# A graph network's setup: one load counter split in two, and the preparation of later layers' weights moved behind the setup

**Profile.** How to read it: one execution, slowest core, us unless ns; L and a number is a source line. 1 busy time by engine, 2 the same in 40 slices (tenths; PEclk the granted TensorE clock), 3 DMA queues, 4 the chain that set the end, 5 groups by cost and what they waited for, 6 DMA issues and landing times. The chain is left out here.

```text
span 6222.7 us, 96271 instructions
## 1 busy us (share of the span) xinstructions
PE 4490.0 (72%) x20660; PEld 2917.7 (47%) x20660; DVE 4827.7 (78%) x8346; ACT 2742.5 (44%) x4592; POOL 4169.2 (67%) x4380
## 2 busy tenths in 40 slices
PE   2577777647777774788888668888884777777597
PEld 1455545435555552454445334544443545454354
DVE  4788888648888885799999759999992999999601
ACT  1477777637777774233333323333331333333200
POOL 3777777567777774777777577777764777777400
PEclk9788888758888885899998879899985888888798
DMA  6666666446666662777776567777762777777576
GB/s 227 146 171 166 171 167 174 131 109 168 168 173 168 172 169 71 167 186 185 185 185 179 133 142 185 183 187 183 184 162 63 201 197 197 196 197 196 156 246 211
DMA packets 1543471, 1066.91 MB, mean 171 GB/s; under 512 B 746803, under 2 KB 1360185, under 8 KB 1543345
## 3 DMA queue, kind: packets, MB, share of 16 engines
q1 hardware_dynamic: 1061660, 592.99, 34.7%
q0 software_dynamic: 140192, 282.81, 20.2%
q10 hardware_dynamic: 341492, 189.66, 10.2%
HBM read 686.65 MB, written 463.12 MB: 185 GB/s over the span
## 5 line engine op out<-in xcount | busy, mean ns | idle before, releaser
L573 POOL DMA_INDIRECT rows<-table,ix x4080 | 3881.4, 951 | 1248.9 <-issue 1214.6
L599 PEld LDWEIGHTS ps<-cst,rows 128*128 128x128 f32 x4896 | 753.1, 227 | 494.8 <-issue 494.8
L834 ACT ACTIVATE rows<-ps 128x512 f32<-128x512 f32 x1020 | 607.1, 595 | 840.0 <-PE ps L651 816.6
L817 ACT ACTIVATE arg<-dl 128x512 f32<-128x512 f32 x510 | 319.5, 626 | 1472.0 <-DVE dl L765 1426.6
L723 DVE TENSOR_TENSOR_SCAN ex<-fl,ex,ps 128x512 f32<-128x512 bf16 x510 | 648.3, 1271 | 364.3 <-PE ps L608 363.2
L599 PE MATMUL ps<-cst,rows 128*128 128x128 f32 x4896 | 831.4, 322 | 0.0
L758 DVE TENSOR_TENSOR_SCAN Nx<-ps,Nx,fl 128x512 f32<-128x512 f32 x510 | 649.0, 1273 | 0.0
L798 DVE TENSOR_TENSOR_SCAN num<-ps,num,pv 128x512 f32<-128x512 f32 x510 | 648.4, 1271 | 0.0
L792 DVE TENSOR_TENSOR_SCAN den<-ps,den,wt 128x512 f32<-128x512 f32 x510 | 640.0, 1255 | 0.0
L597 PE MATMUL ps<-cst,rows 128*128 128x128 f32 x1632 | 318.6, 355 | 433.8 <-DMA rows<-table,ix 427.3
L651 PE MATMUL ps<-cst,num 128*128 128x128 f32 x2040 | 557.5, 289 | 0.0
(11 more groups left out here) (272 smaller groups left out, 7862.4 us busy)
## 6 DMA issues: line engine op xcount, KB each, us to landing
ends<-rows ACTq DMA_DIRECT2D x612, 256.0 KB
fl<-flags SPq DMA_DIRECT2D x1020, 128.0 KB
xd<-spread SPq DMA_DIRECT2D x1020, 128.0 KB
counts<-M SPq DMA_DIRECT2D x610, 200.0 KB
ends<-rows SPq DMA_DIRECT2D x408, 256.0 KB
rows<-table,ix POOLq DMA_INDIRECT x4080
TT<-counts SPq DMA_DIRECT2D x12, 3200.0 KB, 11.0
rows<-counts SPq DMA_DIRECT2D x12, 3200.0 KB, 11.7
```

The source lines that it names most:

```text
L573: pool.indirect_dma_start(out=Gt[s][:, j, h, :], out_offset=None, in_=table[:, :], in_offset=on_axis0(ix[s][:, k:k + 1])) \
L599: last = pe.matmul(cols, rows, ident, start=False, stop=(j == J - 1))
L834: act.activation(O[s][:, :, 2 * k:2 * k + 2, :], pN[:, :].rearrange("p (j c f) -> p c j f", j=2, c=2), ACT.Copy) \
```

**Starting point.**

| what | us |
|---|---|
| time, median of 3 runs | 6214.59 (6213.06 to 6216.35) |
| the profiled execution's own time | 6224.51 |
| its span in the profile | 6222.7 |
| busy in the span: PE, DVE, ACT, POOL | 4490.0, 4827.7, 2742.5, 4169.2 |
| DMA over the span | 1066.91 MB, mean 171 GB/s |
| DVE busy from 42.70 to 91.02 | 0 |
| first gather of the first pass (POOL L573) starts at | 161.19 |

**Computes.**

```python
edge_index = jnp.stack([src, dst])
x = _layernorm(x + _L0_gnn_ref(edge_index, x, ...), axis=-1)                 # gat1, gat2
x = _layernorm(x + _L1_gnn_ref(x, edge_index, edge_attr_32, ...), axis=-1)   # tc1, tc2
x = _layernorm(x + _L2_gnn_ref(src, dst, x, edge_attr_3, ...), axis=-1)      # pt
x = _layernorm(x + _L3_gnn_ref(x, edge_index), axis=-1)                      # gc1, gc2
...
def _gat_conv(x, src, dst, num_nodes, W, a_s, a_d, heads, out_ch):
    h = (x @ W).reshape(-1, heads, out_ch)
    alpha_s = (h * a_s[None]).sum(-1)
    alpha_d = (h * a_d[None]).sum(-1)
    e = alpha_s[src] + alpha_d[dst]
    ...
# the point transformer's edge network, whose weights the change moves
d = jax.nn.gelu(layer_norm(x @ Wd1 + bd1, g1, b1), approximate=False)
d = jax.nn.gelu(layer_norm(d @ Wd2 + bd2, g2, b2), approximate=False)
w2 = features @ W2
logits = w1[target] - w2[source] + d
```

**Patch.** The 65 loads counted on one semaphore, `setup_loaded`. Now the first 14 of them (edge targets, the two ids at the middle, features, the attention weights and vectors) count on `setup_loaded`, and the other 51 on `weights_loaded`; order and queue of the loads stay. VectorE's setup waits for the 14. The centring of the edge network's weights, the sign change in `wc["pt"]` and the turning of `bd2` leave the setup and stand in two new functions: `network_dve` runs behind `setup_dve` and ahead of `windows_dve`, and `network_pe` behind TensorE's tables of `gat1` and ahead of `windows_pe`. TensorE and ScalarE wait for `network_ready` before they go on.

```diff
-            def load(dst, src, name="setup_loaded"):
+            def load(dst, src):
                 n[0] += 16
-                act.dma_start(dst, src).then_inc(sem(name), 16)
+                act.dma_start(dst, src).then_inc(sem("setup_loaded" if n[0] <= 16 * EARLY else "weights_loaded"), 16)
...
-        LOADS = 6 + 1 + 2 + 1 + 4 + 2 * (8 + 2 + 1) + 3 + 3 + 2 * (1 + 1 + 1 + 4 + 1)
+        EARLY = 6 + 1 + 2 + 1 + 4
+        LOADS = EARLY + 2 * (8 + 2 + 1) + 3 + 3 + 2 * (1 + 1 + 1 + 4 + 1)
...
+        def network_pe(pe):
+
+            pe.wait_ge(sem("network_centred"), 1)
             pe.matmul(ps[7][:, 0:1], bd2row[:, :], cst[0:1, CI:CI + 1], start=True, stop=True) \
                 .then_inc(sem("bd2_turned"), 1)
+            pe.wait_ge(sem("network_ready"), 1)
...
-            dve.wait_ge(sem("setup_loaded"), 16 * LOADS)
+            dve.wait_ge(sem("setup_loaded"), 16 * EARLY)
...
-            for t, p in ((wd1, 7), (wd2, 128), (bd2row, 1)):
-                v = t[:, :].rearrange("p (c f) -> p c f", c=2)
-                c(dve.tensor_reduce(mcol[0:p, :], v, AX, ALU.add))
-                c(dve.tensor_scalar(mcol[0:p, :], mcol[0:p, :], -1.0 / D, None, ALU.mult))
-                c(dve.tensor_tensor(v, v, mcol[0:p, :].unsqueeze(2).to_broadcast([p, 2, 64]), ALU.add))
-            c(dve.tensor_scalar(wc["pt"][0:64, 0:64], wc["pt"][0:64, 0:64], -1.0, None, ALU.mult))
             dve.sem_inc(sem("amat_made"), 1)
...
-            dve.wait_ge(sem("bd2_turned"), 1)
-            c(dve.tensor_copy(pv4[:, 2:3], ps[7][:, 0:1]))
...
+        def network_dve(dve):
+
+            c = dve_chain(dve)
+            dve.wait_ge(sem("weights_loaded"), 16 * (LOADS - EARLY))
+            for t, p in ((wd1, 7), (wd2, 128), (bd2row, 1)):
+                v = t[:, :].rearrange("p (c f) -> p c f", c=2)
+                c(dve.tensor_reduce(mcol[0:p, :], v, AX, ALU.add))
+                c(dve.tensor_scalar(mcol[0:p, :], mcol[0:p, :], -1.0 / D, None, ALU.mult))
+                c(dve.tensor_tensor(v, v, mcol[0:p, :].unsqueeze(2).to_broadcast([p, 2, 64]), ALU.add))
+            c(dve.tensor_scalar(wc["pt"][0:64, 0:64], wc["pt"][0:64, 0:64], -1.0, None, ALU.mult))
+            dve.sem_inc(sem("network_centred"), 1)
+            dve.wait_ge(sem("bd2_turned"), 1)
+            c(dve.tensor_copy(pv4[:, 2:3], ps[7][:, 0:1]))
+            dve.sem_inc(sem("network_ready"), 1)
...
             for q in range(P):
                 tables_pe(pe, KINDS[0], q)
+            network_pe(pe)
             windows_pe(pe)
...
             setup_dve(dve)
+            network_dve(dve)
             windows_dve(dve)
...
                 tables_act(act, KINDS[0], q)
+            act.wait_ge(sem("network_ready"), 1)
```

**Predicted.** The prediction took setup to be bound by VectorE's 48.31 us wait for the last of 65 loads. A cast 26 us earlier, less 2 us for the starts, gave 24 us, with 4 us hidden: 6190 us, range 6183 to 6203.

**Effect.** New time over old: 0.9968, so close to no change.

| | before | after |
|---|---|---|
| time, median of 14 runs each, us | 6222.43 (6213.06 to 6228.66) | 6200.63 (6192.25 to 6214.64) |
| ratio after to before | | 0.9968 (95% interval 0.9961 to 0.9976) |
| the profiled execution's own time, us | 6224.51 | 6196.25 |
| its span, us | 6222.7 | 6194.4 |

The kernel is faster by 0.32%, about 20 us (0.0032 times 6222). With 14 runs the median of before stands 8 us above that of the first three runs; the ratio is the figure to use. In the setup these lie closer together: the cast of the gathered rows starts at 79.33 us in the changed kernel, and at 79.00 and 79.02 us in two kernels whose edits stand behind it.

The account below looks back on a forecast made before the run.

Parts of the forecast that it names:

- The 14 loads are in by 45 to 60 us: VectorE's setup wait: 14th load issued at 35.20 us, last of all took 10 us, so the 14 in by 45 to 60.
- The feared case: Setup: the 14 loads share rings with clearing stores, land nearly as late; cast hardly moves, pass delayed 4 us: about 6218 us.
- The cast starts at about 79 us: VectorE's cast of the rows GpSimd gathered: starts when the gathers are in, about 79 us, 26 us earlier than 105.33.
- 2 us go off: Storing and reading of the starts: 2 us taken off for meeting the tail of clearing traffic and loads.
- The moved preparation costs some 4 us: Behind the tables, ahead of the window work: a TensorE round trip of some 4 us, hidden by 25 us of slack.
- 24 us in sum: Whole kernel: 26 us earlier at the cast less 2 us at the starts, 24 us gained; passes unchanged.

**Why the prediction was right in its mechanism, and what it mis-sized.**

The main cause of the gain is the wait that was taken away. VectorE stood 48.31 us for all loads, the last of which only the preparation of later layers' weights needed; now it stands 15.07 us, for the first 14, and the next thing to wait for, the gathered rows, lets their cast start at 79.33 us where it used to start at 105.33. With that wait alone put back the kernel took 6216.61 us, 0.9991 of before (0.9982 to 1.0001); with the change as it is, 0.9968 (0.9961 to 0.9976). With the wait put back TensorE's first work of the first pass starts at 176.75 us, against 180.83 before and 159.09 after: of the 21.7 us that the change wins there, 17.7 are the wait's, and 4.1 stay without it.

Point by point:

- *The 14 loads are in by 45 to 60 us, estimated from the 10 us that the last load took.* They were in at 57.76 us, 22.7 us after the issue of the 14th at 35.05. It held near its late end, thanks to the width of the range: 10 us would have made it 45. The 10 us were read while the DMA engines were emptying (a share of 0.33 from 84 to 88 us), and the 14 landed among the clearing stores (0.86 from 40 to 60 us). The gathers, which came in 20 us later, hid this. The feared case, that the 14 come nearly as late as the rest because they share their way with the clears, did not arise: the traffic of the loads stands in another queue of the trace (q10) than that of the clears (q1), and they were in at 57.76 us, where all loads were in at 91.02 before.
- *The cast starts at about 79 us, 26 us earlier, when the gathers are in.* It starts at 79.33 us, 26.0 us earlier.
- *2 us go off because the stores and reads of the starts meet the tail of the clears and loads.* This is the term that was mis-sized. Before, 1.65 us passed between the issue of the first store and that of the read; after, 7.74. The loss is 6.1 us. The prediction gave no source for its 2 us, and the trace of before had the larger part: the clearing stores kept 16 DMA engines busy to about 82 us, and a third of them to 92.5 us, while the starts would now be ready at 88.5. The flag stores, whose values VectorE makes earlier but which SyncE issues only at 78.92 us, behind its last clear, lengthen that tail. In a kernel that issues the flags behind the starts 2.8 us came back; in one that issues the last 8 clears behind the starts, so that the flags also go out early, 6.65 us. The rows of the kernel before:

```profile
114.51 0.26 SPq L1292 DMA_DIRECT2D starts_d<-starts  x1
...
116.16 0.25 SPq L1295 DMA_DIRECT2D endsn<-starts_d  x1
```

- *The moved preparation costs some 4 us ahead of the window work, hidden by 25 us of slack.* From the end of TensorE's work on the tables of `gat1` (the rows below) to the end of the window work 10.3 us passed before (145.42 to 155.70) and 14.9 after (125.52 to 140.38), so the move cost 4.6 us: the window comparison, which ran beside the making of the tables, now waits for the round trip over TensorE as well. The slack between the end of the window work and TensorE's first pass work fell by more, from 25.1 us to 18.7 (140.38 to 159.09), because the first pass also came 21.7 us earlier and the tables only 19.9. The cost stayed hidden. Before:

```profile
139.33 6.09 PE L1045 MATMUL ps<-wc_gat,xT 65*125 65x192 f32 x16 [0.67 <-ACT xT L1033]
```

And after:

```profile
119.42 6.10 PE L1045 MATMUL ps<-wc_gat,xT 65*125 65x192 f32 x16 [0.67 <-ACT xT L1033]
```

- *24 us in sum.* The first pass's work on TensorE starts 21.7 us earlier; the ratio gives 20 us, with an interval from 15 to 24. The 2 us set aside for the stores were 4.1 us too few, and 2 us that the prediction did not have came back between scatter and first gather; that these two errors partly cancel is luck. GpSimd's gather of the crossing row waited 2.03 us for the targets' write before, and 0.36 after. Why that wait shrank was not tried; with the wait for all loads put back it was gone too.

The time of 6200.63 us stands 10 us above the forecast 6190, mostly because the forecast counted from 6214.59 us, the first three runs, while the larger set has before at 6222.43.

The rows of the windows view that show the tail, in the kernel before and then in the kernel after (columns: the window and its length in us, busy time of PE, PEld, DVE, ACT and POOL with instructions, then TensorE's granted clock, the share of the 16 DMA engines, and GB/s):

```profile
80.00:84.00 4.00, 0.00 (x0) 0.00 (x0) 0.00 (x0) 1.28 (x1) 0.00 (x0) 1.00 0.68 261
84.00:88.00 4.00, 0.00 (x0) 0.00 (x0) 0.00 (x0) 0.00 (x0) 0.00 (x0) 1.00 0.33 127
88.00:92.00 4.00, 0.00 (x0) 0.00 (x0) 0.86 (x4) 0.00 (x0) 0.00 (x0) 1.00 0.32 130
92.00:96.00 4.00, 0.00 (x0) 0.00 (x0) 3.49 (x15) 0.00 (x0) 0.00 (x0) 1.00 0.02 9
```

```profile
76.00:80.00 4.00, 0.00 (x0) 0.00 (x0) 0.67 (x1) 0.00 (x0) 0.00 (x0) 1.00 1.02 394
80.00:84.00 4.00, 0.00 (x0) 0.00 (x0) 3.97 (x2) 1.28 (x1) 0.00 (x0) 1.00 0.74 284
84.00:88.00 4.00, 0.00 (x0) 0.00 (x0) 3.97 (x2) 0.00 (x0) 0.00 (x0) 1.00 0.34 133
88.00:92.00 4.00, 0.00 (x0) 0.00 (x0) 0.39 (x2) 0.00 (x0) 0.00 (x0) 1.00 0.32 131
92.00:96.00 4.00, 0.00 (x0) 0.00 (x0) 0.00 (x0) 0.00 (x0) 0.00 (x0) 1.00 0.28 101
```

In the kernel after all 16 engines are full up to about 82 us; then about a third of their time is used for another 13 us. The starts, ready at 88.5 us, fall into that stretch, and the read that waits for their landing is issued at 96.25 us, when it has ended. In the DMA view of the stretch 89 to 97 us the bytes are nearly all those of SyncE's queue (q1 moved 0.80 MB, ScalarE's q10 0.00 MB, in 0.1% of the engines' time), so the late weight loads are not what fills it.

The packets that the trace recorded show what does. From 84 to 92 us clears move, five packets at a time for 6.9 of the 8 us. Their last ends at 92.8 us, the last of the flags at 95.5 us, and the 125 packets of the starts move only between 94.8 and 95.8 us. The last clear ends at 92.7 us in the kernel before too.

The Trainium skill, on its page "DMA: Bandwidth & Descriptors", in the section "Why a DMA increments its semaphore by 16 and not by 1", says that a DMA from these queues runs on the largest number of engines up to 16 that divides the slowest dimension of both of its sides, and on the lowest-numbered ones. By that rule transfers of 125 partitions, such as the features and the starts, run on 5 engines, and those of 102, such as the targets' ids and the flags, on 6: those engines would have more to do than the others, finish last, and be the ones on which the starts stand. The trace agrees in size: never more than five packets of the features and six of the targets' ids move at once, and the share of the tail is 0.34 and 0.32, where 5 of 16 would be 0.31. The packets name no engine, and no run here spread these transfers in another way: that the tail is clears, five at a time, is shown; that the uneven spread makes it is argued, not shown.

**What to carry to other kernels.**

A single semaphore over many loads makes the first user wait for the last load; split the count at what the next stretch needs, and look in the trace for what it will wait for next, since that and not the removed wait bounds the gain (here 26 us of 48). Then ask what the earlier work will meet: stores of 12 KB that landed within 1.65 us of their issue on an idle queue took 7.7 us when they came 26 us sooner, into the end of a burst of clears. Before moving such a burst out of the way, look for who waits for the burst itself: with 8 clears moved the ends were there 6.65 us earlier, but the scatter waited 10.96 us for the late clears, and the first gather of the first pass came only 2.6 us earlier.

**What the hardware showed that was not expected.**

- The clears did not end at once: after some 80 us of nearly full use (share 0.86 to 1.03 in stretches of 20 us) they went on five packets at a time to 92.8 us, and with the flags behind them a third of the DMA capacity stayed busy for about 13 us (share 0.34, 0.32 and 0.28). A small store issued in that time on the same queue at 88.5 us moved its first packet at 94.8 us.
- The same small stores, issued from GpSimd's queue into the same tail, still needed 4.8 us from the second issue to the landing, against 7.4 from SyncE's and 1.35 on a drained queue. Of the 16 packets of the starts 11 moved at once there, and five waited some 2.6 us, as many as there were clears moving at a time. Why the read from that queue then took 3.2 us, against 1.7 from SyncE's, stays open.
